# Attention's first maximum steps cut from 32 to 11, its first rows read back during the projection, and later row loads issued two at a time

### What is the reference?

```python
def _L0_attn_a_ref(x, Wq, Wk, Wv):              # x: (2, 2048, 256), 16 heads of 16
    q = jnp.einsum('bse,hed->bhsd', x, Wq)      # k and v in the same way
    scores = jnp.einsum('bhsd,bhtd->bhst', q, k) / jnp.sqrt(jnp.asarray(dh, x.dtype))
    causal = jnp.tril(jnp.ones((s, s), dtype=bool))
    scores = jnp.where(causal, scores, jnp.asarray(-jnp.inf, x.dtype))
    attn = jax.nn.softmax(scores, axis=-1)
    out = jnp.einsum('bhst,bhtd->bhsd', attn, v)
    return out.transpose(0, 2, 1, 3).reshape(b, s, h * dh)

x = x + _L0_attn_a_ref(_layernorm(x, axis=-1), L0_attn_a_Wq, L0_attn_a_Wk, L0_attn_a_Wv)
x = x + _L0_ffn_ref(_layernorm(x, axis=-1), L0_ffn_weight)
x = x + _L0_attn_b_ref(_layernorm(x, axis=-1), ...)   # the mixture
x = x + _L0_ffn_ref(_layernorm(x, axis=-1), L0_ffn_weight)
```

### What does the change do?

The first attention block starts its tiles after 11 maximum steps (`FIRST_LEAD`), not 32; in the first group a ramp places more maximum steps among the first 24 tiles, and from there the order is that of before. The rows of batch 0, group 0 are read back in four portions of 512 tokens, each right after projection step 0, 1, 2 and 3, when that step's stores have landed; before, they were read in one go after step 5. The rows of batch 1, group 0 are no longer the first loads of the attention block: `max_rows` and two weight pieces come first. These and all later row loads (of the other batch, for the turn that follows) are issued two at a time, ahead of the waits for the first six weight pieces of an expert.

```diff
@@ -215,13 +215,21 @@
         pe.wait_ge(self.low_done_s, i + 1 + 1)
-def load_qk(sp, env, qk_parts, b, g):
-
-    for t, (buf, split) in enumerate(((env["q"][b], SPLIT_Q), (env["k"][b], SPLIT_K))):
+def load_qk_rows(sp, env, qk_parts, b, g, n):
+
+    t, r = divmod(n, len(SPLIT_Q))
+    buf, split = ((env["q"][b], SPLIT_Q), (env["k"][b], SPLIT_K))[t]
+    src = qk_parts[t, split[r], g * GRP * DH:(g + 1) * GRP * DH, b * SEQ:(b + 1) * SEQ]
+    sp.dma_start(buf[DH * r:DH * (r + 1)], src.rearrange("(j d) t -> d j t", d=DH)).then_inc(env["qk_loaded"][b], 16)
+
+
+def load_qk_block(sp, env, qk_parts, i):
+
+    for t, (buf, split) in enumerate(((env["q"][0], SPLIT_Q), (env["k"][0], SPLIT_K))):
         for r, p in enumerate(split):
-            src = qk_parts[t, p, bass.ts(g, GRP * DH), b * SEQ:(b + 1) * SEQ]
-            sp.dma_start(buf[DH * r:DH * (r + 1)], src.rearrange("(j d) t -> d j t", d=DH))\
-              .then_inc(env["qk_loaded"][b], 16)
+            src = qk_parts[t, p, 0:GRP * DH, bass.ds(i * 512, 512)]
+            sp.dma_start(buf[DH * r:DH * (r + 1), :, bass.ds(i * 512, 512)], src.rearrange("(j d) t -> d j t", d=DH))\
+              .then_inc(env["qk_loaded"][0], 16)
 def load_piece(sp, env, e, job, win_t, wout_t, taps_t):
@@ -331,13 +339,13 @@
                         dst = qk_parts[j // 2, :, (j % 2) * P:(j % 2 + 1) * P, bass.ds(i * 512, 512)]
                         sp.wait_ge(low_done, i * 4 + j + 1 + 4)
                         sp.dma_start(dst.rearrange("a p t -> p a t"), part[:, p, j]).then_inc(stored[p], 16)
-                    if left == SBLK // 2 - 2:
-
-                        for j in range(2):
-                            sp.wait_ge(stored[j], (i + 1) * 32 + 64)
-                        load_qk(sp, env, qk_parts, 0, 0)
-
-                pipeline(step)
+                    if i < SBLK // BATCH:
+
+                        sp.wait_ge(stored[p], (i // 2) * 64 + 64 + 64)
+                        load_qk_block(sp, env, qk_parts, i)
+
+                for i in range(SBLK):
+                    step(i, i % 2, SBLK - 1 - i)
             @block.scalar
             def _(act):
...
+LEAD, FIRST_LEAD = 32, 11
...
@@ -504,17 +512,17 @@
     return out
-def attention_prologue():
-
-    return with_lifts(max_stream()[:LEAD])
-
-
-def attention_order(final):
+def attention_prologue(lead):
+
+    return with_lifts(max_stream()[:lead])
+
+
+def attention_order(first, final):
     stream = max_stream()
-    stream = with_lifts(stream[LEAD:] + ([] if final else stream[:LEAD]))
+    stream = with_lifts(stream[FIRST_LEAD if first else LEAD:] + ([] if final else stream[:LEAD]))
     tiles = [(b, q, u) for b, q in attention_blocks() for u in range(4 * (q + 1))]
     per_batch = len(tiles) // BATCH
     last_block = per_batch - 4 * QBLK
@@ -528,6 +536,13 @@
         else:
             target = early + (2 * per_batch - early) * (y - last_block) // (per_batch - last_block)
         target += (x // per_batch) * 2 * per_batch
+        if first:
+            late = LEAD - FIRST_LEAD
+            target += late
+            ramp = ((0, 0), (4, 17), (12, 41), (24, 73))
+            for (x0, m0), (x1, m1) in zip(ramp, ramp[1:]):
+                if x0 <= x < x1:
+                    target = min(target, m0 + (m1 - m0) * (x + 1 - x0) // (x1 - x0))
         mine = []
         while at < len(stream) and (made < target or stream[at][0] != "max"):
             mine.append(stream[at])
@@ -582,13 +597,19 @@
         ps_m = ctx.enter_context(nc.psum_tensor("at_ps_m", [P, 2, 2, 512], F32))
         ps_o = ctx.enter_context(nc.psum_tensor("at_ps_o", [P, 512], F32))
-        prologue, loop_order, final_order = attention_prologue(), attention_order(False), attention_order(True)
+        prologue, first_prologue = attention_prologue(LEAD), attention_prologue(FIRST_LEAD)
+        first_order, loop_order = attention_order(True, False), attention_order(False, False)
+        final_order = attention_order(False, True)
         kinds = [o[0] for o in loop_order]
         n_score, n_value, n_block = kinds.count("score"), kinds.count("value"), BATCH * QBLK
         SLOT_KINDS = ("max", "lift", "turn")
         n_pro = sum(o[0] in SLOT_KINDS for o in prologue)
         pro_lifts = sum(o[0] == "lift" for o in prologue)
         n_slot = sum(k in SLOT_KINDS for k in kinds)
+        first_pro = sum(o[0] in SLOT_KINDS for o in first_prologue)
+        first_lifts = sum(o[0] == "lift" for o in first_prologue)
+        assert first_pro % 2 == 0
+        assert first_pro + sum(o[0] in SLOT_KINDS for o in first_order) == n_pro + n_slot
         assert n_pro % 2 == 0 and n_slot % 2 == 0 and n_score % GRP == 0 and n_value % 2 == 0
         qk_loaded = env["qk_loaded"]
...
@@ -615,28 +636,26 @@
             def _(sp):
                 for j in range(2):
                     sp.wait_ge(env["stored"][j], (SBLK // 2 + 1) * 64)
-                load_qk(sp, env, qk_parts, 1, 0)
                 for b in range(BATCH):
                     sp.dma_start(kb[b][QK_ROWS:S_ROWS], max_rows).then_inc(rows_set, 16)
                 for job in range(2):
                     load_piece(sp, env, 0, job, win_t, wout_t, taps_t)
-                def expert(e, last):
-                    for job in range(JOBS):
-                        sp.wait_ge(env["piece_done"], e * JOBS + job + 2)
-                        store_piece(sp, env, e, job)
-                        if job + 2 < JOBS:
-                            load_piece(sp, env, e, job + 2, win_t, wout_t, taps_t)
-                        elif not last:
-                            load_piece(sp, env, e + 1, job + 2 - JOBS, win_t, wout_t, taps_t)
-
-                for g in range(NGRP - 1):
+                for g in range(NGRP):
                     for b in range(BATCH):
-                        expert(g * BATCH + b, False)
-                        sp.wait_ge(valued, item_end(b, g + 1))
-                        load_qk(sp, env, qk_parts, b, g + 1)
-                for b in range(BATCH):
-                    expert((NGRP - 1) * BATCH + b, b == BATCH - 1)
+                        e, other, group = g * BATCH + b, 1 - b, g + b
+                        for job in range(JOBS):
+                            if group < NGRP and 2 * job < QK_DMAS:
+                                if job == 0 and e:
+
+                                    sp.wait_ge(valued, item_end(other, group))
+                                for n in range(2 * job, 2 * job + 2):
+                                    load_qk_rows(sp, env, qk_parts, other, group, n)
+                            sp.wait_ge(env["piece_done"], e * JOBS + job + 2)
+                            store_piece(sp, env, e, job)
+                            after = e * JOBS + job + 2
+                            if after < EXPERTS * JOBS:
+                                load_piece(sp, env, after // JOBS, after % JOBS, win_t, wout_t, taps_t)
                 for j in range(2):
                     sp.wait_ge(env["piece_stored"][j], EXPERTS * JOBS // 2 * 16 + 16)
...
@@ -667,13 +686,13 @@
                     link(pool.tensor_tensor(nm3[:, :, 1], nm_r[:], zero[:], ALU.add))
                     pool.tensor_tensor(nm3[:, :, 2], nm_r[:], nm3[:, :, 1], ALU.subtract).then_inc(nm_ready, 1)
-                for n in range(pro_lifts):
+                for n in range(first_lifts):
                     cut_max(n)
                 for t in range(KTILES):
                     ins = copy_v(0, 0, t)
                 ins.then_inc(v_copied[0], 1)
-                def turn(g, order):
+                def turn(g, order, pro_lifts=pro_lifts):
                     n_lift = v = 0
                     for step in order:
                         kind, b, q = step[:3]
...
@@ -697,7 +716,8 @@
                         elif kind == "moments":
                             following.root_of(pool, q, q % 2)
-                for g in range(NGRP - 1):
+                turn(0, first_order, first_lifts)
+                for g in range(1, NGRP - 1):
                     turn(g, loop_order)
                 turn(NGRP - 1, final_order)
...
@@ -708,7 +728,7 @@
                     _, b, q, qt, pair, ch = step
                     if (qt, pair, ch) == (0, 0, 0) and q == 0:
-                        pe.wait_ge(qk_loaded[b], (g + 1 + ahead) * QK_DMAS * 16)
+                        pe.wait_ge(qk_loaded[b], (g + 1 + ahead + (0 if b else SBLK // 2 - 1)) * QK_DMAS * 16)
                     diag = ch == q
                     width = (qt + 1) * P if diag else 512
                     rows = q * 512 + qt * P
...
```

More of the change, by code:

```diff
@@ L468 @@
               74: [("apply", 0, 1)]}
-LEAD = 32
+LEAD, FIRST_LEAD = 32, 11
 def attention_blocks():
@@ L685, in turn @@
                             t, odd = divmod(v % (n_value // BATCH), 2)
-                            if t < KTILES and odd and (order is loop_order or b == 0):
+                            if t < KTILES and odd and (order is not final_order or b == 0):
                                 if t == 0:
@@ L733, in _ @@
```

(12 more changed lines are left out.)

### Where does the old version spend its time?

One profiled execution on the slowest core, in us unless ns is written; L12 is line 12 of the kernel. 1 busy time (PEld: TensorE's weight loads), 2 busy tenths in 40 slices (PEclk: granted clock), 3 DMA queues, 4 the chain that ended last, 5 costly groups with the idle time before them and its releaser, 6 DMA issues. The chain is left out here.

```text
span 2032.3 us, 32784 instructions
## 1 busy us (share of the span) xinstructions
PE 1818.6 (89%) x11313; PEld 1109.0 (55%) x11313; DVE 1182.8 (58%) x1554; ACT 959.0 (47%) x1859; POOL 1046.6 (51%) x1600
## 2 busy tenths in 40 slices
PE   6858999999999999999997663999999999999955
PEld 5733333333333333333332653888888888888845
DVE  5748778687887868787783647333333333333325
ACT  4513566666666666666666520333333333333314
POOL 6524344444254444425435635666666666666625
PEclk9867999999999999999999775999999999999988
DMA  4496246283644628363332730236345563654333
GB/s 154 143 157 115 99 105 171 80 165 100 110 144 105 171 81 162 114 117 124 115 99 93 282 125 16 71 71 196 67 124 151 191 197 70 200 154 110 70 73 111
DMA packets 115207, 254.17 MB, mean 125 GB/s; under 512 B 16142, under 2 KB 63956, under 8 KB 110932
## 3 DMA queue, kind: packets, MB, share of 16 engines
q1 hardware_dynamic: 88924, 205.50, 36.3%
q0 software_dynamic: 26128, 46.59, 10.2%
HBM read 167.06 MB, written 84.97 MB: 124 GB/s over the span
## 5 line engine op out<-in xcount | busy, mean ns | idle before, releaser
L815 ACT ACTIVATE at_probs<-at_ps_s 128x512 f32<-128x512 f32 (+3 forms) x1280 | 595.0, 536 | 387.1 <-PE at_ps_s L761 202.3
L839 DVE TENSOR_REDUCE at_mx<-at_ps_m 128x2 f32<-128x1024 f32 (+3 forms) x640 | 657.9, 1061 | 163.2 <-PE at_ps_m L717 81.2
L717 PE MATMUL at_ps_m<-at_k,at_q 96*128 96x512 bf16 (+3 forms) x1280 | 368.3, 361 | 38.7 <-PEq L309 19.4
L761 PE MATMUL at_ps_s<-at_q,at_k 108*128 108x512 bf16 (+3 forms) x1280 | 370.6, 357 | 21.9 <-DVE at_q L857 11.6
L1423 POOL DMA_INDIRECT mx_got<-xn_d,rows_g x284 | 272.4, 959 | 178.9 <-PE mx_ps_h L1457 103.6
L1464 PE MATMUL mx_ps_x<-w_buf,mx_h_hi 128*128 x1136 | 363.9, 402 | 0.0
L779 PE MATMUL at_ps_o<-at_probs,at_v 128*32 128x512 f32 (+3 forms) x2560 | 303.5, 547 | 3.5 <-ACT at_o_t L823 1.1
L761 PEld LDWEIGHTS at_ps_s<-at_q,at_k 108*128 108x128 bf16 x1280 | 107.6, 98 | 348.1 <-ACT at_probs L815 245.4
L1464 PEld LDWEIGHTS mx_ps_x<-w_buf,mx_h_hi 128*128 128x128 f32 x1136 | 209.0, 189 | 44.7
L1588 DVE TENSOR_TENSOR mx_a_lo<-mx_ps_a,mx_a_hi 128x512 fp32r<-128x512 f32 x71 | 49.1, 692 | 310.5 <-ACT mx_a_hi L1558 310.5
L1464 PE MATMUL mx_ps_x<-w_buf,mx_h_lo 128*128 x568 | 225.2, 396 | 0.0
(11 more groups left out here) (202 smaller groups left out, 2715.1 us busy)
## 6 DMA issues: line engine op xcount, KB each, us to landing
wexp<-ex_out SPq DMA_DIRECT2D x96, 512.0 KB, 2.9
w_buf<-wexp SPq DMA_DIRECT2D x32, 1536.0 KB, 15.0
ex_raw<-win_t SPq DMA_DIRECT2D x80, 256.0 KB, 4.8
ex_taps<-taps_t SPq DMA_DIRECT2D x64, 256.0 KB, 4.5
qk_parts<-pj_part SPq DMA_DIRECT2D x32, 384.0 KB, 2.7
at_q<-qk_parts SPq DMA_DIRECT2D x48, 256.0 KB, 9.2
at_k<-qk_parts SPq DMA_DIRECT2D x48, 256.0 KB, 20.0
mx_got<-xn_d,rows_g POOLq DMA_INDIRECT x284, 2.8
```

Of the source, the lines that this page charges most:

```text
L717: ins = pe.matmul(ps_m[:, slot, i, 0:width], qb[b][0:QK_ROWS, h, rows:rows + P], kb[b][0:QK_ROWS, h, ch * 512:ch * 512 + width], start=Tru ...
L761: ins = pe.matmul(ps_s[:, s % S_BANKS, 0:width], kb[b][0:S_ROWS, h, u * P:(u + 1) * P], qb[b][0:S_ROWS, h, q0:q0 + width], start=True, sto ...
L815: act.activation(probs[:, unit % 2, h, 0:width], ps_s[:, s % S_BANKS, 0:width], ACT.Exp, scale=SCORE_SCALE).then_inc(exped, 1)
L839: dve.tensor_reduce(mx[:, q % 2, qt, 2 * pair:2 * pair + 2, ch], ps_m[:, slot, :, 0:width], AX.X, ALU.max).then_inc(slot_read, 1)
```

### How long did it take before?

| | before |
|---|---|
| time, median of 3 runs | 2034.14 us (2031.16 to 2037.13) |
| the profiled execution's own time | 2034.37 us |
| its span | 2032.3 us |
| PE busy | 1818.6 us, 89% |
| DVE busy | 1182.8 us, 58% |
| ACT busy | 959.0 us, 47% |
| POOL busy | 1046.6 us, 51% |
| mean granted TensorE clock | 0.94 |

### What was expected?

Transfers and an order of work were taken to hold up the kernel around the change, TensorE to limit steady groups. Gains of 11.5 (start) and 28 (front) less 18 (among tiles) gave 21.5 us less: 2012.5 us, range 2003 to 2023.

### What happened to the run time?

New time over old: 0.9967, so close to no change.

The changed kernel takes 2027.33 us (median; 2022.28 to 2031.41), the kernel before 2033.91 us in the same comparison (2028.45 to 2039.76). The ratio is 0.9967, with a 95% interval of 0.9957 to 0.9977: 0.33% faster, 6.6 us. The forecast was 21.5 us and a range that ended at 2023.

What follows compares the result with a forecast made beforehand.

Steps and rivals of the forecast that it cites:

- The shorter lead: Before the first tiles: 11 steps run alone, an estimated 13 us instead of 41; 18 us given back among the tiles.
- The start: Projection's end: first loads spread over four earlier steps, so attention starts near 119 us, some 11.5 us sooner.
- The first exponential: ScalarE's first exponential in attention comes near 132 us, 39.5 us sooner, not held by the other batch's loads.
- the price of the 21 steps among the tiles: First 24 tiles: 21 moved maximum steps cost 15.5 us if TensorE binds, up to 22 if VectorE does; 18 taken.
- The second step that failed: After the first tiles: same order as before, steady groups change little, TensorE the limit, rows in time; no term in sum.
- The strongest rival: Seven batch turns: rows land after the first maximum step needing them, 8 us each, adding 56 us; slower overall given 0.03.

### Why was the prediction wrong?

**The main cause.** The change has a part that gains and one that loses. With 32 maximum steps in advance kept and only the transfers changed, the kernel took 2014.80 us, 18.8 us less than before. Starting the tiles after 11 steps instead takes 12.5 us of that back, and 2027.33 us are left. The shorter lead was forecast to gain 10 us (28 in front less 18 among the tiles). It is a loss: in the profiles it gained 23.2 us in front and lost 30.8 among the tiles.

**The start was right.** The prediction said that twelve row loads in front of the last stores held the end of the projection, and that attention would start near 119 us, 11.5 us sooner. It started at 117.58, 13.1 us sooner. With the first rows read back in one go again, the start went back to 131.22 us and the time rose by 13.8 us, so this part goes to the end in full. While the loads that were in the way ran, the transfer engines were full and moved some 120 GB/s. Each of these loads writes 16 partitions. Once they were through, the last stores moved 291 GB/s and more. Two windows of the kernel before (window, length, busy PE, PEld, DVE, ACT and POOL, granted clock, share of DMA, GB/s):

```profile
115.00:120.00 5.00, 0.00 (x0) 0.00 (x0) 0.00 (x0) 0.00 (x0) 2.52 (x3) 0.63 1.06 121
...
127.00:129.00 2.00, 0.00 (x0) 0.00 (x0) 0.00 (x0) 0.00 (x0) 0.00 (x0) 0.50 1.05 291
```

By the Trainium skill ("SBUF — State Buffer", section "Door 1: The DMA port swizzle") the rate of a transfer follows the ports that its partitions reach, and 16 partitions were measured there at 104 GB/s; the trace agrees in size, with 121. No run here changes the number of partitions of a load.

**The first exponential was right, in part by luck.** It was forecast near 132 us, and came at 132.21. The start was 1.6 us better than forecast, and the steps in front saved 26.2 us instead of 28. Of these 26.2, 3.1 are due to the maximum rows, which no longer wait behind row loads: with the transfers changed and 32 steps in front the same stretch took 37.8 us in place of 40.9.

**The step that failed is the price of the 21 steps among the tiles.** The prediction took 18 us, from 0.74 us of TensorE to 1.06 us of VectorE a step, as if a step cost only the busier engine's time. The stretch from the first exponential to the turn of the third block's outputs grew by 27.9 us. Measured against the kernel with 32 steps in advance, the moved steps cost 30.8 us, 1.47 us each, and alone in front they take only 23.2 us, 1.10 each, though the granted clock was 0.50 there all the time. Of the 30.8 us, TensorE's busy time is 19.0 (91.58 less 72.61), at a mean clock of 0.91 against 0.99, and its idle time 11.8. The waits name the idle time: 6.8 us more for reductions (7.7 against 0.9) and 3.7 more for placed rows (5.4 against 1.7).

Neither engine is full (VectorE 84.94 us and TensorE 91.58 us busy of 107.20). The maximum steps have two slots in PSUM, the memory that TensorE writes. So when a tile carries three or four steps, TensorE waits for a reduction of 1.2 us before the next step and all that stands behind it in its order, scores and values among them, and VectorE waits while those run. With VectorE's reductions there cut to 128 columns the stretch lost 14.0 us, and TensorE's waits for reductions were gone, which shows this part. The other 16.8 us stayed: 14.6 of TensorE's busy time, 0.69 us a step, near the forecast's 0.74, and 2.2 of its idle time.

**The borders were not in the forecast.** The order of the first group (its ramp) puts the last maxima of a block one step ahead of its first score. TensorE waited for the placed rows at three borders of the first batch (2.6 us at the longest), each time with the granted clock at 0.50 for several microseconds after it; the kernel before waited at one. With the reductions cut short three such waits were left, 4.0 us in place of 5.4, so 2.3 us of the 3.7 that they cost lie in the 16.8. What the drops of the clock cost in this stretch was not separated.

**The second step that failed put the later groups at nothing.** The prediction said that from there the order is the same as before and that steady groups should change little. The order was the same, the time was not: from the third turn to the end of attention the profiled executions took 860.9 us before and 866.2 us after. At each later batch's fourth block TensorE stops for nearly 2 us in both kernels. After it the granted clock stood at 0.50 (1.2 GHz) for nearly 7 us, for about 3.4, or not at all. The time from a batch's second turn of outputs to its third is 39.6 us with the long drop, 38.1 to 38.8 with the short one, and 37.2 to 38.1 with none. In the profiled executions the changed kernel had the longest each time, the kernel before in two of six, the kernel with 32 steps in none. With four more maximum steps placed ahead of this border the stops were gone, and the kernels with 11 and with 32 steps took the same 883 us for this part. So where the clock does not drop, the shorter lead costs nothing there. The Trainium skill ("TensorE: Matmul & The Clock Gate", section "HAM oscillation — how this bites in real kernels") describes a kernel that waits in every round of its loop and falls back to the lower clock each time; the trace agrees in kind, 0.50 after such a stop, but here not every stop brings it. Why the kernels with 11 steps and loads in pairs had the long drop at every one of these stops (one profile of each of three kernels, six stops each) is not settled. It need not be so in every execution: the six of the kernel with 32 steps fell into two groups, near 2010 us at a mean clock of 0.946 to 0.948 and near 2018 us at 0.938 to 0.940, and the twenty of the changed kernel ran from 0.936 to 0.944.

**The strongest rival did not occur.** Rows that land too late for the first maximum step that needs them were given as the way to 2069 us. No wait of a maximum step for a row load is seen, and with the later loads issued in one go the kernel took 2023.51 us, not resolved from the 2027.33 of the loads issued two at a time.

The parts of the two profiles add up: 39.3 us gained at the first exponential, 27.9 lost by the third turn, 5.3 lost in the rest of attention, 1.5 after it; 4.6 us remain of the span, 6.6 by the medians. From the forecast gain of 21.5 us one comes to the 4.6 with 1.6 us more at the start, 1.8 less in front, 9.9 less among the first tiles and 6.8 less behind them.

### What carries over to other kernels?

Price a piece of work that is moved into a loop of another rhythm by what it costs there, not by its time on the busiest engine: with two buffers between them, both engines can have idle time and still be the limit together. Work that runs alone in front is worth moving only if it costs less among the rest than alone; here it was 1.47 us a step against 1.10. And judge the parts of a change one by one: loads taken out of the way of a stage's last stores and of the next stage's first small load gained 18.8 us, which the other half of the same change hid.

### What was not expected of the hardware?

- The same stop of TensorE, 0.34 us of work in 2 us, was followed by a granted clock of 0.50 for nearly 7 us at one border and of 1.00 at the next, in one execution of one kernel. The six later stops of an execution can all have the long drop (39.6 us each interval) or none of them (37.2 to 38.2 us). Two profiles with the same order of work from there on took 866.2 and 855.5 us for that part. Six executions of one kernel fell into two groups 8 us apart, the slower one at the lower mean clock.
- Maximum steps that ran alone in front had a granted clock of 0.50 for all of their 37.7 us, with TensorE busy for 30.0 of them, and still cost less each (1.10 us) than among the tiles (1.47 us), where the mean clock was 0.91.
- Four more maximum steps ahead of a border removed both the stop and the drop, with the clock at 1.00 over 120 us, and made the group (two batches) 4.0 us longer. A full clock is not by itself a faster kernel.
